# A seventh tile of gathered rows taken from GpSimd, and edge coefficients moved from VectorE to TensorE, in a relational graph layer

## The diff under test

One more tile, tile 5 of group 9, is taken from GpSimd, which then fetches 58 tiles a superstep. Of its 128 rows, 96 are copied as columns by VectorE (three more chunks, 13 in all with those copied ahead) and 32 are fetched by SyncE one by one. Groups 1 and 3 now hold two chunks on VectorE, and group 9, which had none, holds one. VectorE's two products and its sum that made the coefficients of a superstep are replaced: SyncE loads edge types in a layout by relation (`kinds`), VectorE compares them once (`which`, 128x640), TensorE multiplies by the coefficients in five small matmuls ahead of group 8, and VectorE copies the result. The new tile is turned together with the last one, ahead of group 9, and the two are copied out separately. The edge types go to a table in device memory during the start.

```diff
@@ -62,30 +62,35 @@
     COL0 = 3
     BUILD = COL0 - 1
     SP_TILE = (8, GT - 1)
-    COL_TILES = ((4, 0), (4, 1), (8, GT - 3), (8, GT - 2), (10, GT - 2), (10, GT - 1))
+    COL_TILES = ((4, 0), (4, 1), (8, GT - 3), (8, GT - 2), (9, GT - 1), (10, GT - 2), (10, GT - 1))
+    PART_AT = 96
     OFF_POOL = (SP_TILE,) + COL_TILES
     ROW_B = 4 * D
     LOADS = 32
     CHUNKS = P // LOADS
 
 
-    AHEAD_ACT, AHEAD_DVE, FULL_DVE, FULL_ACT, SHARED, LAST_ACT = range(len(COL_TILES))
+    AHEAD_ACT, AHEAD_DVE, FULL_DVE, FULL_ACT, SHARED, PART, LAST_ACT = range(len(COL_TILES))
     EARLY = (AHEAD_ACT, AHEAD_DVE)
-    DVE_CHUNKS = [(FULL_DVE, c) for c in range(CHUNKS)] + [(SHARED, c) for c in range(CHUNKS // 2)]
+    DVE_CHUNKS = [(FULL_DVE, c) for c in range(CHUNKS)] + [(SHARED, c) for c in range(CHUNKS // 2)] + [
+        (PART, c) for c in range(PART_AT // LOADS)]
     ACT_CHUNKS = [(SHARED, c) for c in range(CHUNKS // 2, CHUNKS)] + [
         (i, c) for i in (FULL_ACT, LAST_ACT) for c in range(CHUNKS)]
-    DVE_STEPS = (0, 1, 2, 3, 4, 5)
-    AHEAD_STEPS = (6, 7, 8, 10)
-    TURNS = ((2, (AHEAD_ACT, AHEAD_DVE)), (6, (FULL_DVE, FULL_ACT)), (8, (SHARED,)), (9, (LAST_ACT,)))
+    DVE_STEPS = ((0,), (1, 2), (3,), (4, 5), (6,), (7,), (8,))
...
+    TURNS = ((2, (AHEAD_ACT, AHEAD_DVE)), (6, (FULL_DVE, FULL_ACT)), (7, (SHARED,)), (9, (PART, LAST_ACT)))
     NEV = len(TURNS)
     RELATIONS = 4
+    COEFS = 8
+    KT = P // NR
+    KBL = -(-ST // KT)
     NCT = len(COL_TILES)
     FUSE = 3
     NDC, NAC = len(DVE_CHUNKS), len(ACT_CHUNKS)
     HALF_P = P // 2
     assert sorted(i for _, tiles in TURNS for i in tiles) == list(range(NCT))
-    assert NDC == len(DVE_STEPS) and len(AHEAD_STEPS) == CHUNKS and all(COL_TILES[i][0] < LAST_G and COL_TILES[i][1] < LAST_T - 1 for i in EARLY)
...
@@ -542,6 +577,20 @@
                                      h_bytes[bass.ds(at[i], ROW_B)].rearrange("(a e) -> a e", a=1)
                                      ).then_inc(s_row, 16)
 
+            def fetch_rest(s):
+
+                j, t = COL_TILES[PART]
+                hold(sp, s_agg, s * SG + (j - BACK + 1))
+                to = rows_at(s, j)[:, t, :].bitcast(U8)
+                _, at = nc.values_load_multi_w_load_instructions(
+                    row_now[0:1, P:NROW], engines=[mybir.EngineType.SP], min_val=0,
+                    max_val=(N - 1) * ROW_B,
+                    skip_runtime_bounds_check_because="the copy that uses it checks its own bounds")
+                for i in range(NROW - P):
+                    p = PART_AT + i
+                    sp.dma_start(to[p:p + 1, :], h_bytes[bass.ds(at[i], ROW_B)].rearrange("(a e) -> a e", a=1)
+                                 ).then_inc(s_rest, 16)
+
...
                     list_ahead(s + 1)
+                    hold(sp, s_which, s)
+                    list_kinds(s + 1)
                     fetch_rows(s, 3 * LOADS, P)
+                    fetch_rest(s)
                     store_and_load(0, s)
...
                     if with_columns(s) and j == SP_TILE[0]:
                         hold(pe, s_row, (s - COL0) * (16 * P) + 16 * P)
+                    if with_columns(s) and j == COL_TILES[PART][0]:
+                        hold(pe, s_rest, (s - COL0) * (16 * (P - PART_AT)) + 16 * (P - PART_AT))
...
+            def make_coefficients(s):
+
...
+                if with_columns(s - 1):
+                    hold(pe, s_ev, (s - 1 - COL0) * NEV + len([1 for at, _ in TURNS if at < COEFS]))
+                to = p_out[REST][:, 0:KT * KBL * NB].rearrange("p (t k b) -> p k t b", k=KBL, b=NB)
+                for k in range(KBL):
+                    last = nc.tensor.matmul(to[:, k, :, :], which[:, k, :], comp_diag, start=True, stop=True)
+                last.then_inc(s_cpe, 1)
...
+                    if groups == SG and j == COEFS:
+                        make_coefficients(s + 1)
                     group(s, j, groups)
...
+            def compare_types(s):
+
+                hold(dve, s_kind, s * 16)
+                if not (isinstance(s, int) and s == 1):
+                    dve.wait_ge(s_cpe, s - 1)
+                nc.vector.tensor_tensor(which.rearrange("p k e -> p (k e)"), kinds.rearrange("p k e -> p (k e)"),
+                                        relation[:, :].to_broadcast([P, KBL * P]), ALU.is_equal).then_inc(s_which, 1)
+
+            def keep_coefficients(s):
+
+                hold(dve, s_cpe, s)
+                dve.wait_ge(s_M, s * SG)
+                nc.vector.tensor_copy(w_coef.rearrange("p t b -> p (t b)"), p_out[REST][:, 0:ST * NB]).then_inc(s_coef, 1)
 
             def make_here(s, j):
...
@@ -1353,32 +1459,13 @@
                                         p_sum[j % MS][:, 0:KB * WIN].rearrange("p (c w) -> p c w", c=KB),
...
-                            dve.wait_ge(s_hTe, BLOCKS)
-                        hold(dve, s_nextd, (s - COL0) * 16 + 32)
-                    listed = next_dve[0:1, n * LOADS:(n + 1) * LOADS]
-                else:
-                    return None
+            def copy_chunk(listed, i, c, semaphore, behind=None):
+
...
-
-            def copy_columns(j, at):
...
@@ -1386,7 +1473,25 @@
                     e = c * LOADS + k
                     last = nc.vector.tensor_tensor(gT[i][:, :, e:e + 1], hT[:, :, bass.ds(at[k], 1)],
                                                    w_ones.unsqueeze(2), ALU.mult)
-                last.then_inc(s_cold if j in DVE_STEPS else s_aheadd, 1)
+                last.then_inc(semaphore, 1)
+
+            def chunks_at(s, j):
+
+                if with_columns(s) and j < len(DVE_STEPS):
+                    return [(col_dve[0:1, n * LOADS:(n + 1) * LOADS], *DVE_CHUNKS[n], s_cold) for n in DVE_STEPS[j]]
+                if copies_ahead(s) and j in AHEAD_STEPS:
+                    c = AHEAD_STEPS.index(j)
+                    return [(next_dve[0:1, c * LOADS:(c + 1) * LOADS], AHEAD_DVE, c, s_aheadd)]
+                return []
+
...
+                        if PART in tiles:
+                            for place, i in enumerate(tiles):
+                                last = nc.vector.tensor_copy(rows_at(s, g)[0:edges_of(i), t + place, :],
+                                                             p_out[REST][0:edges_of(i), place * D:(place + 1) * D])
+                            last.then_inc(s_ev, 1)
+                            continue
...
                     if j + 2 < groups:
                         make_M(s, j + 2)
-                    elif groups == SG and j == SG - 2:
-                        coefficients(s + 1)
                     if first and j == SG - 1:
                         make_M(s + 1, 0)
                         flush(s, j, off[j])
                     if groups == SG and j == RELATIONS:
-                        relations(s + 1)
+                        compare_types(s + 1)
+                    if groups == SG and j == COEFS:
+                        keep_coefficients(s + 1)
...
+
+                    lists_here(s, j)
+                    chunks = chunks_at(s, j)
+                    for n, chunk in enumerate(chunks):
+                        copy_chunk(*chunk, behind=group_done if n == 0 and j else None)
+                    if not chunks or not j:
+                        group_done()
                     for q in range(2 if groups < SG else 0):
                         if j == q + 1:
                             dve_sum(dve, q, s - 1, P, w_beta)
```

More of the change, by code:

```diff
@@ L69, in build_rgcn @@
     CHUNKS = P // LOADS
-    AHEAD_ACT, AHEAD_DVE, FULL_DVE, FULL_ACT, SHARED, LAST_ACT = range(len(COL_TILES))
+    AHEAD_ACT, AHEAD_DVE, FULL_DVE, FULL_ACT, SHARED, PART, LAST_ACT = range(len(COL_TILES))
     EARLY = (AHEAD_ACT, AHEAD_DVE)
-    DVE_CHUNKS = [(FULL_DVE, c) for c in range(CHUNKS)] + [(SHARED, c) for c in range(CHUNKS // 2)]
+    DVE_CHUNKS = [(FULL_DVE, c) for c in range(CHUNKS)] + [(SHARED, c) for c in range(CHUNKS // 2)] + [
+        (PART, c) for c in range(PART_AT // LOADS)]
     ACT_CHUNKS = [(SHARED, c) for c in range(CHUNKS // 2, CHUNKS)] + [
         (i, c) for i in (FULL_ACT, LAST_ACT) for c in range(CHUNKS)]
-    DVE_STEPS = (0, 1, 2, 3, 4, 5)
-    AHEAD_STEPS = (6, 7, 8, 10)
-    TURNS = ((2, (AHEAD_ACT, AHEAD_DVE)), (6, (FULL_DVE, FULL_ACT)), (8, (SHARED,)), (9, (LAST_ACT,)))
+    DVE_STEPS = ((0,), (1, 2), (3,), (4, 5), (6,), (7,), (8,))
+    AHEAD_STEPS = (7, 8, 9, 10)
+    TURNS = ((2, (AHEAD_ACT, AHEAD_DVE)), (6, (FULL_DVE, FULL_ACT)), (7, (SHARED,)), (9, (PART, LAST_ACT)))
     NEV = len(TURNS)
     RELATIONS = 4
+    COEFS = 8
+    KT = P // NR
+    KBL = -(-ST // KT)
     NCT = len(COL_TILES)
@@ L86, in build_rgcn @@
     assert sorted(i for _, tiles in TURNS for i in tiles) == list(range(NCT))
-    assert NDC == len(DVE_STEPS) and len(AHEAD_STEPS) == CHUNKS and all(COL_TILES[i][0] < LAST_G and COL_TILES[i][1] < LAST_T - 1 for i in EARLY)
-    OFF = 16
```

(157 more changed lines are left out.)

## The program it belongs to

```python
h = relu(layernorm(x))                               # x: 6250 nodes x 256
W = einsum('rb,bio->rio', comp, basis)               # 8 relations, 4 bases
h_all = einsum('ni,rio->nro', h, W)
agg = segment_sum(h_all[src, edge_type], dst, 6250)  # 206,250 edges, sorted by dst
g = gelu(agg + h @ loop_w + h_bias + h)
out = x + layernorm(g) * ln_gamma + ln_beta
```

## The kernel as it stood

| what | value |
|---|---|
| median of 3 runs | 1860.64 us (1860.57 to 1860.68) |
| the profiled execution's own time | 1861.05 us |
| its span in the trace | 1859.3 us |
| mean granted TensorE clock, share of full speed | 0.838 |
| TensorE, matmul busy | 1300.4 us, 70% |
| VectorE (DVE) busy | 1289.5 us, 69% |
| ScalarE (ACT) busy | 1333.3 us, 72% |
| GpSimd (POOL) busy | 1388.3 us, 75% |

### One profiled run, no edit

How to read it: one execution, slowest core, us unless ns; L and a number is a source line. 1 busy time by engine, 2 the same in 40 slices (tenths; PEclk the granted TensorE clock), 3 DMA queues, 4 the chain that set the end, 5 groups by cost and what they waited for, 6 DMA issues and landing times.

```text
span 1859.3 us, 54263 instructions
## 1 busy us (share of the span) xinstructions
PE 1300.4 (70%) x8021; PEld 1196.2 (64%) x8021; DVE 1289.5 (69%) x8514; ACT 1333.3 (72%) x10140; POOL 1388.3 (75%) x1485
## 2 busy tenths in 40 slices
PE   2387777667676677786776767777757677767676
PEld 1376666667666666676766766667657666667566
DVE  6983147677677786776776766767767767767673
ACT  4753328887787777877778777777787777777783
POOL 7777777777777777777777777777777777777773
PEclk7697788888889898887887988978888789788888
DMA  9734734444434444434444444344344444443442
GB/s 332 262 107 140 211 114 117 125 117 118 125 116 117 124 115 119 125 109 125 116 117 125 116 118 125 114 118 123 109 125 117 117 124 116 117 125 108 126 118 68
DMA packets 113717, 239.69 MB, mean 129 GB/s; under 512 B 30013, under 2 KB 64586, under 8 KB 113432
## 3 DMA queue, kind: packets, MB, share of 16 engines
q0 software_dynamic: 70208, 191.76, 35.8%
q1 hardware_dynamic: 41964, 39.07, 6.8%
q10 hardware_dynamic: 1260, 6.40, 0.8%
HBM read 224.31 MB, written 12.81 MB: 128 GB/s over the span
## 4 chain that ended last, share of the span: by engine, by line
POOL 51%; issue 23%; DVE 7%; PE 6%; ACT 6%; DVEq 3%; DMA 2%; ACTq 1%; POOLq 1%; SPq 0%
POOL gath L641 51%; DVE early L1387 5%; PE p_sum L760 4%; ACT early L1004 2%; DVEq L1372 2%; ACT dstT L1004 2%; DMA early<-h_table 1%; PE p_out L710 1%; DMA gath<-h_table,src_now 1%; ACTq L996 1%; DVE M L1253 1%; PE p_out L774 1%; POOL hT L641 1%; ACT L893 0%; DVE acc L1352 0%
## 5 line engine op out<-in xcount | busy, mean ns | idle before, releaser
L641 POOL DMA_INDIRECT gath<-h_table,src_now x1397 | 1322.4, 947 | 425.9 <-issue 420.1
L760 PE MATMUL p_sum<-M,gath 128*128 128x128 f32 x6400 | 962.0, 320 | 360.1 <-DMA gath<-h_table,src_now 217.4
L760 PEld LDWEIGHTS p_sum<-M,gath 128*128 128x128 f32 x6400 | 930.0, 233 | 392.9 <-issue 289.2
L1004 ACT COPY early<-hT 128x2 f32 x6848 | 671.6, 190 | 189.7 <-issue 187.8
L1387 DVE TENSOR_TENSOR early<-hT,p_wide 128x2 f32<-128x2 f32 x6848 | 518.0, 152 | 41.8 <-issue 39.5
L1352 DVE TENSOR_TENSOR acc<-acc,p_sum 128x256 f32 x269 | 113.0, 420 | 383.7 <-issue 190.6
L1004 ACT COPY dstT<-hT 128x2 f32 x2688 | 262.3, 190 | 101.1 <-issue 101.0
L1253 DVE TENSOR_TENSOR M<-here,p_wide 128x768 f32<-128x768 f32 x269 | 255.2, 949 | 69.2 <-issue 63.7
L710 PE MATMUL p_out<-basis_sb,acc 128*128 128x256 f32 (+1 forms) x784 | 183.9, 389 | 10.7 <-DVE acc L1352 10.6
L710 PEld LDWEIGHTS p_out<-basis_sb,acc 128*128 128x128 f32 (+1 forms) x784 | 152.7, 196 | 35.7 <-issue 12.7
L1239 DVE TENSOR_TENSOR here<-dloc,p_wide 128x192 f32<-128x192 f32 x269 | 93.3, 347 | 3.2
(11 more groups left out here) (114 smaller groups left out, 712.6 us busy)
## 6 DMA issues: line engine op xcount, KB each, us to landing
gath<-h_table SPq DMA_DIRECT2D x2688, 1.0 KB
gath<-h_table,src_now POOLq DMA_INDIRECT x1397
hT<-in_x SPq DMA_DIRECT2D x8, 768.0 KB, 10.5
h_table<-hT ACTq DMA_DIRECT2D x8, 768.0 KB, 7.4
x_nt<-in_x SPq DMA_DIRECT2D x48, 128.0 KB
h_nt<-h_table SPq DMA_DIRECT2D x48, 128.0 KB
early<-h_table SPq DMA_DIRECT2D x48, 128.0 KB, 3.4
out<-y_nt SPq DMA_DIRECT2D x48, 128.0 KB
```

The costliest lines, as they stand in the source:

```text
L641: pool.indirect_dma_start(to, None, table, bass.IndirectOffsetOnAxis(ap=index, axis=0)).then_inc(semaphore, 16)
L760: last = nc.tensor.matmul(p_sum[j % MS][:, half * P:(half + 1) * P], rows_at(s, j)[:, t, half * P:(half + 1) * P], M[:, j % MS, t, :, :].r ...
L1004: done = nc.scalar.copy(gT[i][:, :, e:e + 1], hT[:, :, bass.ds(at[k], 1)])
```

## Measured

Run time went up by 10.1%.

The changed kernel takes 2049.55 us (median of 4 runs, 2047.22 to 2052.25) against 1860.61 us: 1.1015 times as long, 95% interval 1.1001 to 1.1030. It is 189 us slower.

The account below looks back on a forecast made before the run. GpSimd bounds the loop before, VectorE after: net growth 9.0 us less 4.1 us waiting leaves 4.9, taken as 4.1 us a superstep; 21 supersteps add 86 us to 1860.6, about 1945 us, range 1846 to 1990.

Parts of the forecast that it names:

- That VectorE would become the limit and the kernel slower: Whole loop: VectorE sets a superstep near 78.8 us, 4.1 us more is taken, kernel about 1945 us; chance of slower 0.73.
- VectorE's busy time, +3.4 us forecast: VectorE, per superstep: chunks add 7.2 us, comparison and two copies 1.6 us, coefficient operations taken away save 5.4 us.
- Exposed list loads, +5.6 us forecast: VectorE, three new lists per superstep: two uncovered behind another chunk, 2.2 us each, one half covered, 1.2 us.
- Spare waiting time, 4.1 us forecast as all free to use: VectorE's waits for TensorE's sums, 4.1 us a superstep, all absorb added work, leaving 4.9 us of 9.0 us.
- 0.8 us taken off because some lists would hide: VectorE's lists: some hide behind other work, so 4.1 us a superstep is taken instead of 4.9 us.
- Taking 5.4 us of coefficient work from VectorE as a full gain: VectorE's coefficient operations, per superstep: removing 0.69 us and twice 2.35 us saves 5.4 us.
- The other side, GpSimd still setting the pace at about 1836 us,: Second lists load during first chunks' copies, VectorE's TensorE waits vanish, GpSimd sets pace, near 1836 us; chance of faster 0.2.
- the 26 us that one gather less was to bring: GpSimd's loop: one tile less saves 1.25 us in each of 21 supersteps, at most 26 us if others keep up.

## Afterwards

### Why the prediction was wrong

**The main cause.** The three chunks of columns given to VectorE cost 180 of the 189 us: without them the kernel took 1869.7 us instead of 2049.6. The superstep grew from 73.0 to 82.0 us, and VectorE's program, copies and register loads one behind the other, became its pace. The list loads weigh most: of the 9.0 us more, 7.9 are idle time of VectorE in which its register loads fall, and with the second list of two groups left out and every copy kept, the kernel took 1941.0 us.

**That VectorE would become the limit and the kernel slower** was right in direction; the size was less than half: 1945 us forecast, a loss of 84 us, against 189. Four terms make the difference of 4.9 us a superstep (4.1 forecast, 9.0 measured), to within 0.2 us.

- *VectorE's busy time, +3.4 us forecast:* +3.5 measured. The copies of columns, the three operations taken away, the comparison and the copies of results were sized rightly.
- *Exposed list loads, +5.6 us forecast:* +7.9 us of "issue" idle time. The two second lists cost 2.11 us each, close to the 2.2 that was assumed. What was missed is at the flushes of `p_sum` into `acc`: idle time ahead of them labelled "issue" rose from 177.9 to 272.4 us over 20 supersteps. Group 4's list lost the long product that had covered it (0.82 us), group 9's had 1.57 us exposed instead of 1.2, and groups 3, 6 and 7 added 2.4 us, by the next term.
- *Spare waiting time, 4.1 us forecast as all free to use:* only 2.6 us of the wait for TensorE went, and most of that came back under another name. The 4.1 us were also a mean: before, VectorE waited 1.6 us in each of the first ten supersteps of the loop, while GpSimd was ahead, and 6.3 us in each of the next ten. This is the step that failed in kind. A wait that the trace puts down to TensorE also contains VectorE's own list load, which runs at the same time. Of the 40 such waits ahead of flushes in 20 supersteps, 35 stood in groups 3, 6 and 7. With the change all 60 flushes of these groups waited for "issue" instead, 1.3 us each. Idle time ahead of them fell only from 5.1 to 4.0 us a superstep. A flush of group 3 before, and one after:

```profile
1249.73 0.42 DVE L1352 TENSOR_TENSOR acc<-acc,p_sum 128x256 f32 x1 [2.74 <-PE p_sum L760]
```

```profile
1296.82 0.42 DVE L1458 TENSOR_TENSOR acc<-acc,p_sum 128x256 f32 x1 [1.33 <-issue]
```

- *0.8 us taken off because some lists would hide, and nothing for ScalarE:* no gap of 2.11 us between two chunks became shorter, and the wait for ScalarE grew by 0.4 us.

**Taking 5.4 us of coefficient work from VectorE as a full gain** missed that these operations covered list loads. With the old coefficients put back beside the seventh tile the kernel took 2087.3 us, 83.7 us a superstep against 82.0: 3.9 us of net busy time were worth 1.7. Before the change, a 2.35 us product ran over a list load and the flush behind it had no gap. The Trainium skill's "Perfetto Trace Analysis", section "DVE / Act Engine Instruction (TENSOR_ADD, Activation, etc)", states that the sequencer pushes an operation to the engine's queue and is then free to take the next instruction. The trace agrees in this place.

**The other side, GpSimd still setting the pace at about 1836 us,** was not within reach, and the forecast did not see why. It asked only whether VectorE would keep up. GpSimd had set the pace only in the second half of the loop before, at 73.8 us a superstep; in the first half the other engines took 72.1 us though GpSimd was ahead. With VectorE's new chunks left out, SyncE set the pace at 73.4 us a superstep, 1869.7 us: the 32 rows took 12.2 of the 13.5 us that it had waited for results before. The Trainium skill's "Perfetto Trace Analysis", section "What 'DMA-bound' means", calls solid slices on an issuing engine's track descriptor generation and not data movement. The trace agrees on the solid track: SyncE issued a row of 1 KB every 0.32 us with hardly a wait; what fills a slice no run here shows. With those rows left out too the kernel took 1858.8 us, the same as before, although GpSimd started its last gather 22 us earlier than before. There the trace shows ScalarE and VectorE waiting for each other around the shift of `acc`. So of the 26 us that one gather less was to bring GpSimd gained most, and the kernel nothing: VectorE and SyncE each stood in the way, as the runs show, and behind them what looks in the trace like the ring of ScalarE and VectorE, which no run tested.

### What to carry to other kernels

Before work is moved off the busiest engine, write down for each of the others how long its program takes in one period without its waits; here, by subtracting the waits in the trace, VectorE needed about 68 us of the 73 and SyncE about 58, and the busy shares of 69% to 75%, which leave out register loads and DMA issues, hid it. An idle stretch that ends with another engine's semaphore is not free when the engine's own register loads run under it: price a chunk of work as its operations plus its list load, and ask which operation covers the load. Removing a long operation that covers something gives back only what is left uncovered.

### What the runs showed of the hardware that was not expected

A list of 32 register loads on VectorE leaves a gap of 2.11 us behind a chunk of 32 copies with dynamic addresses, nearly as long as the 2.39 us of the copies it serves. With the list left out the gap was gone. Behind a single product of 2.35 us, such a list left no gap. On SyncE a list of 32 costs 2.0 to 2.3 us and each row issued from it 0.32 us, so that 32 rows cost as much of its time as ten gathers cost of GpSimd's (12.2 us against 1.25 us for a whole gather of 128 rows).
